# Moving the B/C projection, the output projection and the C copy to other places in a selective-scan tower (one TensorE bank remainder kept in PSUM)

**Trace summary.** The page is one execution under the profiler, slowest core; times in us unless marked ns, Lnnn a source line. Parts: engine busy times, 40 slices in busy tenths (PEclk is TensorE's granted clock), DMA queues, the critical chain, the costliest instruction groups (busy, mean ns, idle before and its releaser), DMA issues.

```text
span 1508.7 us, 14090 instructions
## 1 busy us (share of the span) xinstructions
PE 1208.2 (80%) x4136; PEld 554.7 (37%) x4136; DVE 1305.2 (87%) x1403; ACT 989.0 (66%) x1684; POOL 1153.4 (76%) x604
## 2 busy tenths in 40 slices
PE   4776796878868877788666788699998999899876
PEld 1322333324333343243233433244444544354344
DVE  2888888889888898889899999999788878878887
ACT  4786675766866767767466667666575567546556
POOL 6879789798796987978977265599669767978813
PEclk9899999899898998999988899999999899999978
DMA  5421021121210221202210122100000000010001
GB/s 80 154 85 59 22 94 70 68 79 41 95 60 29 84 71 67 77 21 96 81 52 22 42 63 79 44 25 0 1 1 1 1 1 1 0 32 10 1 1 43
DMA packets 22845, 69.85 MB, mean 46 GB/s; under 512 B 4296, under 2 KB 8464, under 8 KB 18576
## 3 DMA queue, kind: packets, MB, share of 16 engines
q1 hardware_dynamic: 22000, 67.38, 12.8%
q0 software_dynamic: 768, 1.57, 0.9%
HBM read 67.11 MB, written 1.84 MB: 46 GB/s over the span
## 4 chain that ended last, share of the span: by engine, by line
PE 29%; DVE 24%; POOL 16%; issue 15%; ACT 9%; POOLq 3%; DVEq 3%; ACTq 1%; DMA 0%
DVE hs L1182 4%; POOL dbu L515 4%; POOL dbu L474 4%; PE ps L1676 4%; DVE decay L1182 3%; DVE arena L1187 3%; POOL arena L482 3%; PE ps L1805 3%; PE ps L1806 2%; PE ps L1807 2%; PE ps L1809 2%; PE ps L1808 2%; PE ps L1651 2%; POOL decay L474 2%; POOLq L462 2%
## 5 line engine op out<-in xcount | busy, mean ns | idle before, releaser
L680 ACT ACTIVATE ps<-delta,tok_par 128x512 f32<-128x512 f32 x384 | 257.1, 685 | 141.2 <-DVE decay L1182 92.2
L515 POOL TENSOR_TENSOR dbu<-xdt,decay 128x512 f32<-128x512 f32 x192 | 251.2, 1321 | 91.1 <-ACT decay L956 89.9
L474 POOL TENSOR_TENSOR dbu<-xdt,arena 128x1536 f32<-128x1536 f32 x85 | 300.5, 3535 | 0.2 <-issue 0.2
L1676 PE MATMUL ps<-arena,ident 128*128 128x512 f32 x512 | 269.9, 653 | 1.9 <-DVE arena L1187 1.9
L1391 DVE TENSOR_TENSOR_SCAN hs<-ps,dbu 128x512 f32<-128x512 f32 x192 | 228.0, 1209 | 9.2 <-ACT ps L948 6.7
L956 ACT ACTIVATE decay<-ps,rmax 128x512 f32<-128x512 f32 x192 | 130.8, 682 | 100.0 <-PE ps L1809 95.5
L1670 PE MATMUL ps<-arena 128*128 128x512 bf16 x128 | 53.9, 421 | 163.7 <-DVE arena L1187 163.6
L948 ACT ACTIVATE ps<-delta,mix_par 128x512 f32<-128x512 f32 x192 | 131.8, 686 | 72.0 <-DVE hs L1391 68.1
L1182 DVE TENSOR_TENSOR_SCAN hs<-ps,dbu 128x512 f32<-128x512 f32 x129 | 148.9, 1204 | 12.2 <-ACT ps L680 11.7
L1182 DVE TENSOR_TENSOR_SCAN decay<-ps,dbu 128x512 f32<-128x512 f32 x129 | 148.9, 1203 | 9.3 <-ACT ps L680 7.4
L1676 PEld LDWEIGHTS ps<-arena,ident 128*128 128x128 f32 x512 | 103.8, 207 | 123.6 <-issue 114.1
(11 more groups left out here) (306 smaller groups left out, 2792.7 us busy)
## 6 DMA issues: line engine op xcount, KB each, us to landing
arena<-b_scratch SPq DMA_DIRECT2D x32, 1024.0 KB, 4.7
wstage<-in_mix_pieces SPq DMA_DIRECT2D x35, 384.0 KB, 3.2
arena<-in_mix_pieces SPq DMA_DIRECT2D x10, 768.0 KB, 4.4
wstage<-in_mix_pieces SPq DMA_DIRECT2D x6, 768.0 KB, 4.4
out<-h SPq DMA_DIRECT2D x4, 384.0 KB, 2.6
arena<-in_L_tok_in_proj_w SPq DMA_DIRECT2D x2, 576.0 KB, 5.4
xdt<-in_mix_pieces SPq DMA_DIRECT2D x1, 768.0 KB, 6.4
arena<-in_ffn_in SPq DMA_DIRECT2D x1, 768.0 KB, 5.6
```

The lines of the kernel that those rows point to most:

```text
L474: g.tensor_tensor(dbu_slot(i), xdt_t, row.to_broadcast([P, NC, T]), ALU.mult).then_inc(s("dbu_done"), 1)
L515: g.tensor_tensor(dbu[:, u % 2, c, :], xdt_m[:, c, :], b_m[:, c, :], ALU.mult).then_inc(s("m_dbu_done"), 1)
L680: A(bank(decay_bank(n, c)), delta2[:, it % 2, c, :], ACT.Exp, scale=A_tok[:, it // SEQS, c, n:n + 1]).then_inc(s("decay_ready"), 1)
L1676: last = mm(bank(c), ident[:, :], prod[:, n % 2, c, :], start=False, stop=n == NS - 1)
```

**Old kernel.**

- time, median of 3 runs: 1511.19 us (1509.32 to 1512.1)
- the profiled execution's own time: 1510.49 us
- span of the trace: 1508.7 us
- granted TensorE clock, mean: 0.919
- busy: DVE / PE / POOL / ACT: 87% / 80% / 76% / 66%
- DVE's waits between 60 and 850 us, the four largest: 24.3 us for POOL's softplus difference, 18.2 and 13.3 us for ACT's decays, 12.4 us for ACT's copy ahead of the B/C split
- one tower iteration (428.55 to 527.51 us): 99.0 us, DVE busy 87.8, PE 77.6, POOL 84.1, ACT 68.8

**Reference program.**

```python
def _mamba_block(x, in_proj_w, conv_w, conv_b, x_proj_w, dt_proj_w, dt_proj_b, A_log, D, out_proj_w):
    xz = x @ in_proj_w
    xr, res = jnp.split(xz, 2, axis=-1)
    ...  # causal convolution, 4 taps, over the tokens
    xr = jax.nn.silu(...)
    A = -jnp.exp(A_log)
    x_dbl = xr @ x_proj_w
    dt, Bm, Cm = jnp.split(x_dbl, [DT_RANK, DT_RANK + D_STATE], axis=-1)
    delta = jax.nn.softplus(dt @ dt_proj_w + dt_proj_b)
    y = _selective_scan(xr, delta, A, Bm, Cm, D)   # h = exp(delta*A)*h + delta*B*u ; y = sum_n C_n*h_n + u*D
    return y * jax.nn.silu(res) @ out_proj_w
x = emb[input_ids]
for i in range(2):
    x = x + _mamba_block(_rmsnorm(x, norm_w[i]), ...)
```

**Change tried.** Three places move. (1) The projection of B, C and dt of the next sequence is queued on PE behind the sums of state 4, where it was queued in state 5 behind the spread of C for state 6 and ahead of state 5's sums. DVE keeps the remainder of the split of B and C in PSUM bank 5 in place of an SBUF tile, and waits for ACT's copies out of that bank first. (2) The output projection of the iteration before, and the two additions to h that follow it, go from states 0 and 1 to states 13 and 14 (in the last iteration they stay in 0 and 1). (3) In states 0 to 5 ACT computes the third decay ahead of copying C, in the other states behind it as before.

```diff
+        def out_states(it):
+            return (13, 14) if it < ITS - 1 else (0, 1)
...
@@ SyncE
-                if it == SEQS:
-                    sp.wait_ge(s("out_done"), 2 * it)
+                if it == SEQS + 1:
+                    sp.wait_ge(s("out_done"), 2 * SEQS)
                     output_weights(1)
@@ ScalarE
                 for n in range(NS):
-                    copy_c(it, n)
+                    if n > 5:
+                        copy_c(it, n)
                     decays(it, n, 2)
+                    if n <= 5:
+                        copy_c(it, n)
@@ VectorE, split_bc
                 dve.wait_ge(s("pieces_high"), nx + 1)
-                v.tensor_tensor(rest[64:P, :], bank(5, 64, P), pc[64:P, :], ALU.subtract)
+                dve.wait_ge(s("dt_copied"), nx + 1)
+                v.tensor_tensor(bank(5, 64, P), bank(5, 64, P), pc[64:P, :], ALU.subtract)
                 dve.drain()
-                v.tensor_copy(pc[64:P, :], rest[64:P, :])
+                v.tensor_copy(pc[64:P, :], bank(5, 64, P))
                 dve.drain()
-                v.tensor_tensor(pc[96:P, :], rest[96:P, :], pc[96:P, :], ALU.subtract).then_inc(s("pieces_ready"), 1)
+                v.tensor_tensor(pc[96:P, :], bank(5, 96, P), pc[96:P, :], ALU.subtract).then_inc(s("pieces_ready"), 1)
@@ VectorE, finish
-                if n in (1, 2):
-                    add_half(it, n - 1)
+                if n - 1 in out_states(it + 1):
+                    add_half(it, n - 1 - out_states(it + 1)[0])
@@ TensorE, conv_proj
                 if c == 1 and nx >= 2:
-                    pe.wait_ge(s("h_added"), nx + 1)
+                    pe.wait_ge(s("h_added"), nx)
@@ TensorE, out_half
+                elif half == 0 and it == ITS - 2:
+                    pe.wait_ge(s("h_added"), it + 2)
                 elif half == 0:
-                    pe.wait_ge(s("z_copied"), NC * (it + 2))
+                    pe.wait_ge(s("z_copied"), NC * (it + 3))
@@ TensorE, prepare
-                if n == 5:
-                    bc_proj(nx)
@@ TensorE, main loop
-                    if n < 2 and it >= 1:
-                        out_half(it - 1, n)
+                    if it >= 1 and n in out_states(it):
+                        out_half(it - 1, n - out_states(it)[0])
                     if it + 1 < ITS:
                         prepare(it + 1, n)
...
                     sum_head(it, n)
                     if n >= 1:
                         sum_tail(it, n - 1)
+                    if n == 4 and it + 1 < ITS:
+                        bc_proj(it + 1)
```

**Effect.** The kernel needs nearly the same time, 0.32% less.

The changed kernel takes 1508.05 us against 1512.15 us for the kernel before, timed on the same chips: ratio 0.9968, 95% interval 0.9959 to 0.9977. It is faster, by 4 to 5 us (0.3%) and not by the 15 us that were forecast; the time lies inside the forecast range, close to its upper end. The profiled execution has a span of 1504.2 us (before 1508.7).

A forecast was written before the change was run, and what follows sets the result against it. DVE was taken to set the pace, busy 87.8 of a 99 us iteration. Terms -1.8 -1.2 +1.6 -1.0 = -2.4 us in each of six or so iterations, about -15 us: 1496 us, range 1482 to 1509.

The forecast's parts named there:

- The step that failed: States 5 to 12: the 5.18 us B/C projection starts about 4.5 us earlier; the sum has no term for states 7 to 12.
- state 2 and the first tap: State 2: the third decay's 1.35 us wait goes, with some 0.4 us for the convolution's first tap, together -1.8 us.
- the two additions: States 1 and 2: two additions to h, 0.5 us each, leave and hide in the later stall, -1.0 us an iteration.
- states 5 and 6 with the split: Decay 0.5 us earlier in state 5, projection earlier ahead of the split, state 6 paying; net about -1.2 us an iteration.
- The 0.8 us charged to state 6: State 6: the early projection stands ahead of the spread of C, third decay still behind the copy; costs about 0.8 us.
- The cost in states 13 to 15: Low-clock PE does the output projection first, so state 15's spread of C comes about 2 us later; +1.6 us an iteration.
- The strongest way to the other side: Slow clock in states 13 to 15 costs 3 us more, state 6 gives back 1 us: about 1520 us; slower had 0.11.

**Why the direction was right and the size was wrong.**

The main cause of the small gain is the earlier B/C projection. With it put back (and the remainder of the split with it) and the other two moves kept, the kernel takes 1492.15 us (ratio to before 0.9854); with it, 1508.05 us (0.9968). The output projection's move and the early decay earn some 20 us, and moving the B/C projection takes about 16 of them back, mostly through the TensorE clock.

An iteration falls into three stretches of DVE's timeline. "Gate to split" runs from the gate product behind state 0 to the cast in the split of B and C behind state 6, "split to softplus sum" covers states 7 to 12, "softplus sum to gate" states 13 to 15 and the next state 0. The forecast had, over six iterations, a gain of 24 us in the first, nothing in the second and a loss of 9.6 us in the third, about 15 us in all. The traces of the two kernels show a gain of 30.1 us in the first (and 1.85 us ahead of the first split), a loss of 15.6 us in the second and of 11.9 us in the third: 4.5 us in all.

**The step that failed: that a projection taken out of PE's way in states 5 and 6 leaves what follows as it was.** The prediction let states 7 to 12 out of its sum, which put them at nothing without a reason. In the kernel before, PE came out of a wait of 4.0 us ahead of state 6 at the low clock, and the 5.18 us of the B/C projection were what it did meanwhile; after them it was busy and stayed at 2.4 GHz up to the softplus wait. In the changed kernel the projection runs early, at full clock, in 2.84 us. PE then catches up with DVE, waits 3.2 us behind state 6's sums, and the clock is at 1.2 GHz (granted 0.50) from 487.6 to 492 us. State 7's sums take 3.78 us for 1.88, the spread of C behind them comes late, ACT copies it and computes the third decay of state 9 late, and DVE waits 2.01 us. This stretch is 1.4 us longer in three iterations and 2.85 us in four, 15.6 us in all, against a forecast of nothing. "Fillers", matmuls without effect that add a product with a zero matrix to a running sum, tell the clock from the order of the work, since they only add to PE's queue. With 12 of them in the wait behind state 6's sums the kernel took 1497.2 us, 0.8% less than without. With 57, in PE's waits of states 3 to 6 and 12, the stretch was 34.6 us in all seven iterations, against 34.4 us before and 35.8 to 37.2 us without fillers; the kernel took 1484.3 us. The granted clock over the 22 us from the cast on is the last figure but two of each line; the changed kernel, and the same with 57 fillers:

```profile
481.08:503.08 22.00, 18.80 (x36) 6.86 (x35) 18.78 (x18) 14.92 (x23) 16.10 (x7) 0.84 0.38 141
470.12:492.12 22.00, 20.78 (x54) 7.92 (x53) 21.00 (x20) 17.46 (x27) 19.17 (x9) 1.00 0.38 144
```

Taken so over all seven iterations of six kernels (before, changed, B/C projection put back, and the three with fillers), the stretch is 34.4 to 34.7 us in the 25 iterations in which that clock is 1.00, and 35.7 to 37.2 us in the 17 in which it is 0.84 or 0.92. The Trainium skill's page "TensorE: Matmul & The Clock Gate", in Part 1 on the HAM clock gate, says that a hardware monitor halves the array's clock when the engine has been idle and restores it after a busy spell; by that rule, the two levels seen here and the effect of the fillers agree.

**The gain from gate to split was sized too small.** The forecast was 4.0 us an iteration: 1.8 for state 2 and the first tap, 1.0 for the two additions, and 1.2 for states 5 and 6 with the split; measured were 5.0. The difference lies in the last term. The wait ahead of the split went from 1.83 us to nothing and the one in state 5 from 1.80 to 1.41 us, 2.2 us together. The 0.8 us charged to state 6 did not come: behind the early projection PE still waited 1.53 us for DVE before it could spread C for state 6, and DVE did not wait in that state. Not all of this is the B/C move's. With it put back, gate to split is 38.5 us in the later iterations against 37.8: it earned 0.6 us, as the other two moves alone had cut the wait ahead of the split to 0.68 us.

The remainder in PSUM costs a little. The cast in the split takes 0.42 us from SBUF (kernel before) and 0.69 us from PSUM (changed kernel), which is about the 0.3 us by which the stretch that begins with it stays above 34.4 us with the fillers:

```profile
490.43 0.42 DVE L1158 CAST arena<-arena 64x512 bf16<-64x512 f32 x1
481.08 0.69 DVE L1166 CAST arena<-ps 64x512 bf16<-64x512 f32 x1
```

The Trainium skill's page "VectorE: DVE Perf Modes", under "Why PSUM operands drop a tier", states that an operand in PSUM leaves fp32 work at the slowest rate; the two casts agree with it in direction.

**The cost in states 13 to 15 was seen, and sized too small.** The forecast was 1.6 us an iteration, from the output projection at low clock. The mechanism is as foretold (the projection takes 4.04 us, DVE's third decay of state 15 is late by 1.93 us), but from the softplus sum to the gate the loss is 2.0 to 2.3 us in five of the iterations and 11.9 us in all. With the B/C projection put back it is 0.8 to 1.3 us, and the output projection took 3.5 to 3.8 us. With 26 fillers ahead of it the output projection took 2.11 us and the stretch was as short as before in six of seven iterations, 21.7 us: it is the clock that costs, and not the 2.1 us of work.

**Two moves are worth more together.** The early decay alone, forecast as the cure of state 2's wait, shortens gate to split by 0.2 to 1.7 us and takes 0.4% off the time: while PE does the output projection in these states, DVE's wait passes on to the first tap (2.4 us in six before, 11.7 us in seven with the early decay alone). It takes the output projection's move to harvest it: that move added to the early decay brings the stretch from 41.2 to 42.7 down to 38.5 us in the late iterations, and the time to a ratio of 0.9854. The output projection's move alone was not run.

**The strongest way to the other side was half right.** It had the low clock of states 13 to 15 cost 3 us more an iteration and state 6 give back 1 us. Of the first, 0.4 to 0.7 us came true, and the second did not happen; the clock did its harm in states 7 to 9, where nothing had been moved.

What stays open is why the low stretch sits at different places in different iterations. The changed kernel loses 1.4 us from split to softplus sum in its first three iterations and 2.85 in its last four, with the same instructions and the same mean clock of 0.84 in the 22 us behind the cast, and the output projection takes 3.38 us in one and 4.04 in another. The traces show the clock's level, not what decides its moment. That the time nevertheless lies inside the range is owed to the range's width; the forecast of 1496 us was off by 12.

**What to carry to other kernels.**

When work on TensorE is moved out of the way, ask what it leaves behind. A hole in which the engine catches up and its clock falls makes the next stretch run at half speed (here four sum matmuls in 3.78 us for 1.88), and work that seemed to be in the way may have been what absorbed a low clock. Read the granted clock over the whole period, not only at the places that the change touches. When a wait has several causes in one queue, removing the last one moves the wait to the next consumer, and two moves together can be worth several times one of them (here 1.5% of the time against 0.4%).

**What was not expected of the hardware.**

Adding work to PE made the kernel faster: 26 matmuls an iteration that compute nothing, 5.78 us of PE time, took 1.4% off the changed kernel (1487.27 us). With them PE stayed at a granted clock of 1.00 across the 2.19 us that it still waited in one iteration and through the output projection behind it. In the kernel with 57 such matmuls, the same 26 among them, the clock was 1.00 across a wait of 2.18 us too, but 0.58 in the 3.9 us behind it, and the output projection took 3.65 us. A short wait alone does not tell whether the clock will fall.
